# Attention of the inner block: exponents taken from the first scores, weights and features turned by DMA

**Profile.** One profiled execution on the slowest core, in us unless ns is written; L12 is line 12 of the kernel. 1 busy time (PEld: TensorE's weight loads), 2 busy tenths in 40 slices (PEclk: granted clock), 3 DMA queues, 4 the chain that ended last, 5 costly groups with the idle time before them and its releaser, 6 DMA issues.

```text
span 2121.1 us, 35509 instructions; the slowest of 8 cores (2100.4 to 2121.1 us)
## 1 busy us (share of the span) xinstructions
PE 1919.4 (90%) x13312; PEld 927.4 (44%) x13312; DVE 1016.3 (48%) x1859; ACT 860.8 (41%) x1419; POOL 852.1 (40%) x898
## 2 busy tenths in 40 slices
PE   2799999766899998999999999889998999999998
PEld 1355555423445454444444444445544444444443
DVE  1377777634887872222211213787883222224334
ACT  1478888644466662222111103466663121112211
POOL 3567777728776751110000015776770111001100
PEclk9899999877999999999999999999998999999999
DMA  9744344680200003774025340200001865027812
GB/s 178 177 82 88 88 88 97 109 106 28 55 19 17 19 11 60 108 115 58 8 40 80 53 90 6 53 21 14 20 16 31 121 102 79 18 40 139 152 60 99
DMA packets 177475, 145.63 MB, mean 69 GB/s; under 512 B 102508, under 2 KB 152172, under 8 KB 177312
## 3 DMA queue, kind: packets, MB, share of 16 engines
q0 software_dynamic: 63904, 88.56, 25.7%
q1 hardware_dynamic: 113408, 54.80, 11.8%
HBM read 167.40 MB, written 16.78 MB: 87 GB/s over the span
## 4 chain that ended last, share of the span: by engine, by line
PE 68%; DVE 17%; DMA 8%; POOL 3%; issue 2%; ACT 2%; SPq 0%; POOLq 0%; DVEq 0%; ACTq 0%
PE pX L999 9%; PE pJ L771 9%; PE pJ L999 6%; DVE cols L1296 5%; PE pJ L909 4%; PE pJ L979 4%; PE pJ L980 4%; PE pS L979 3%; PE tbf L980 3%; PE pS L980 3%; PE pX L980 3%; PE pX L979 3%; PE tr L979 3%; DMA w1bf<-w1p 3%; DMA o_pt<-o_p 3%
## 5 line engine op out<-in xcount | busy, mean ns | idle before, releaser
L513 POOL DMA_DIRECT2D w1bf<-w1p x44 | 40.5, 922 | 588.1 <-PE tbf L980 553.1
L1117 ACT ACTIVATE i_pt<-pX 128x768 bf16<-128x768 f32 (+2 forms) x232 | 159.2, 686 | 197.7 <-PE pX L863 185.4
L1296 DVE TENSOR_REDUCE cols<-pS 128x2 f32<-128x768 f32 (+2 forms) x232 | 184.2, 794 | 78.3 <-PE pS L837 73.7
L999 PE MATMUL pX<-w2bf,geglu 128*128 128x512 bf16 x880 | 199.6, 380 | 0.0
L1428 DVE SCALAR_TENSOR_TENSOR geglu<-pX,b1a_sb,gelu 128x512 bf16<-128x512 f32 x88 | 62.0, 747 | 267.2 <-PE pX L980 267.2
L1181 ACT ACTIVATE gelu<-pJ,b1g_sb 128x512 f32<-128x512 f32 x88 | 55.7, 684 | 291.2 <-PE pJ L980 291.2
L979 PE MATMUL pJ<-ln2T,w1bf 128*128 128x512 bf16 x352 | 139.9, 397 | 21.0 <-DMA w1bf<-w1p 16.3
L1181 ACT ACTIVATE gelu<-pS,b1g_sb 128x512 f32<-128x512 f32 (+1 forms) x88 | 55.7, 683 | 240.5 <-PE pS L980 240.5
L980 PE MATMUL pJ<-ln2T,w1bf 128*128 128x512 bf16 x352 | 139.8, 397 | 0.0
L1428 DVE SCALAR_TENSOR_TENSOR geglu<-tr,b1a_sb,gelu 128x512 bf16<-128x512 f32 (+1 forms) x44 | 33.0, 750 | 213.0 <-PE tbf L980 213.0
L979 PE MATMUL pS<-ln2T,w1bf 128*128 128x512 bf16 (+1 forms) x352 | 133.5, 379 | 0.0
(11 more groups left out here) (186 smaller groups left out, 4119.1 us busy)
## 6 DMA issues: line engine op xcount, KB each, us to landing
w1bf<-w1p POOLq DMA_DIRECT2D x40, 1024.0 KB, 11.0
w2bf<-w POOLq DMA_DIRECT2D x42, 256.0 KB, 11.8
x_scratch<-x_sb POOLq DMA_DIRECT2D x16, 512.0 KB, 3.8
x1b<-x_scratch SPq DMA_DIRECT2D x16, 512.0 KB, 4.6
h2B<-x_sb SPq DMA_DIRECT2D x32, 254.0 KB
out<-x_sb SPq DMA_DIRECT2D x15, 512.0 KB, 2.9
i_wqkv<-wqkv POOLq DMA_DIRECT2D x16, 384.0 KB, 11.4
x_sb<-x POOLq DMA_DIRECT2D x1, 4096.0 KB, 84.2
```

Of the source, the lines that this page charges most:

```text
L513: pool.dma_start(bass.AP(FB[l].w1[n % 2], 0, [[4096, 128], [512, 8], [1, gw]]), bass.AP(dram[f"w1p{l}"].tensor, w1_off[grp * 4][0], [[2 * ...
L999: last = pe.matmul(ps[:, 0:512], B.gg[0:kw, (ii * NHT + kk) * 128:(ii * NHT + kk) * 128 + 128], B.w2[0:kw, kk * D + n * 512:kk * D + n * 5 ...
L1117: act.activation(bass.AP(IB[e // NT].pt[n % 3], 0, [[768, 128], [384, 2], [1, w]]), bass.AP(pX, 0, [[1024, 128], [512, 2], [1, w]]), AF.Ex ...
L1296: dve.tensor_reduce(i_mxp[e % 2][u % 2][:, u // 2 * 2:u // 2 * 2 + 2], bass.AP(pS, 0, [[1024, 128], [512, 2], [1, w]]), AX.X, ALU.max)._wa ...
```

**Timings so far.**

| what | value |
|---|---|
| TensorE busy, whole span | 1919.4 us (90%) |
| VectorE, ScalarE, GpSimd busy, whole span | 1016.3, 860.8, 852.1 us |
| chain that ended last, by engine | TensorE 68%, VectorE 17%, DMA 8% |
| inner attention of layer 0, of layer 1 | about 480 to 810 us, about 1310 to 1630 us |
| ScalarE exponent, two halves of 256 or 384 columns (L1117) | 599, 811 ns |
| ScalarE copy of 128x128, of 128x512 bf16 out of PSUM (L1111) | 275, 604 ns |
| VectorE maximum over 512, over 768 columns (L1296) | 687, 946 ns |
| GpSimd product with the scales (L617), once a tile | 726 ns |
| transposing DMA of 128x768 in the outer attention, to landing | 2.5 us median, 6.6 us at most |

**Task.**

```python
h = shift_token(x)                         # second half of the features comes from the token before
q, k, v = split(h @ wqkv)                  # 8 heads of 64
q = l2norm(q) * qs; k = l2norm(k) * ksc
q, k = rotary_xpos(q, k)
sim = einsum('bhwid,bhwjd->bhwij', q * 8, k_of_this_and_the_previous_window)   # windows of 512
sim = where((i < j) | (i > j + 512) | (j == -1), -max, sim)
x = x + softmax(sim) @ v @ wo
...
x = x + (a * gelu(g)) @ w2 + b2            # a, g = split(layernorm(shift_token(x)) @ w1 + b1)
```

**Patch.**

- The keyed scores, the three-part negated maxima and their turn are gone. Scores are computed once, four blocks of a pair at a time, alternately into `pS` and `pX`; a fifth block (the diagonal) goes into a bank of its own, `dg`, the former bank of the turns.
- VectorE takes the negated maximum of the four blocks and of the diagonal and joins them; ScalarE takes the exponents with that as its bias, one instruction for each head and bank, and writes bf16 weights, query by key.
- A transposing DMA, issued by SyncE, turns the weights of a pair (128x1280); another turns the 128x1024 input features. The carried column of the shift moves to VectorE.
- The turns left to TensorE share the two projection banks. Each projection runs in one step instead of two.
- The product of rotation and scale moves from GpSimd to VectorE. The first two loads of w1 are issued in eight pieces each, one piece a step.

```diff
+    dg = tbf.ap().bitcast(F32)
...
-    ITURNS = {0: ("m0", 0), 1: ("qT", 1), 3: ("oT", -1), 4: ("m1", 0), 6: ("xT", 3), 7: ("kT", 2)}
-    IMAIN = {1: ("k", 2), 3: ("q", 2), 4: ("o0", -1), 5: ("o1", -1), 7: ("v", 2)}
...
-    IFIRST = {0: ("k", 2), 2: ("q", 2), 4: ("o0", -1), 5: ("o1", -1), 6: ("v", 2)}
...
+    ITURNS = {1: ("qT", 1), 3: ("oT", -1), 7: ("kT", 2)}
+    IMAIN = {0: ("k", 2), 2: ("q", 2), 4: ("o0", -1), 5: ("o1", -1), 6: ("v", 2)}
+
+    def i_scored(it, p):
+        return (it, p // 2 + 2) if p < 4 else (it + 1, p // 2 - 2)
+
+    def i_weighed(it, p):
+        return (it, (p - 3) // 2) if p >= 3 else (it - 1, 3)
+
+    def i_exponent(it, p):
+        return (it, p // 2 + 1) if p < 6 else (it + 1, 0)
...
             key = ITURNS[p][0], l * NT + it + ITURNS[p][1]
-            take_turn(key, it_done[key])
+            take_pj(key, it_done[key])
+        if p in IMAIN and ok(it + IMAIN[p][1]):
+            key = IMAIN[p][0], l * NT + it + IMAIN[p][1]
+            take_pj(key, ip_done[key])
...
+        def turn_inner_weights(e, pr):
+            n, w = 4 * e + pr, 2 * keys(e % NT)
+            B = IB[e // NT]
+            sp.wait_ge(iA_e, n + 1)
+            if n >= 3:
+                sp.wait_ge(iP_av, n - 2)
+            sp.dma_start(bass.AP(B.pt[n % 3], 0, [[1280, 128], [128, w], [1, 128]]), B.p[n % 3][:, 0:w * 128],
+                         transpose=True).then_inc(D_ip[n % 3], 16)
+
+        def turn_features(e):
+            B, t = IB[e // NT], e % NT
+            sp.wait_ge(iA_xb, e + 1)
+            if t >= 2:
+                sp.wait_ge(*(iP_pj, ip_no["v", e - 2] + 1))
+                sp.wait_ge(iV_c, e)
+            elif e == 0:
+                sp.wait_ge(oG_k, NT)
+            sp.dma_start(bass.AP(B.xT[e % 2], 16, [[8 * 144, 128], [144, 8], [1, 128]]), B.xb[:],
+                         transpose=True).then_inc(D_xT[e % 2], 16)
+
+        def inner_step(l, it, p):
...
-        def load_w1(l, tc, grp):
+        def load_w1(l, tc, grp, j=0, nj=8):
...
             gw = sum(lanes(grp))
             pool.dma_start(
-                bass.AP(FB[l].w1[n % 2], 0, [[4096, 128], [512, 8], [1, gw]]),
-                bass.AP(dram[f"w1p{l}"].tensor, w1_off[grp * 4][0],
-                        [[2 * HID, 128], [2 * HID * 128, 8], [1, gw]])).then_inc(D_w1[n % 2], 16)
+                bass.AP(FB[l].w1[n % 2], j * 512, [[4096, 128], [512, nj], [1, gw]]),
+                bass.AP(dram[f"w1p{l}"].tensor, j * 2 * HID * 128 + w1_off[grp * 4][0],
...
+            pool.wait_ge(iV_ab, e + 1)
...
             e = L + it + 2
-            if p == 1 and ok(it + 2):
-                pool.wait_ge(D_rot[it % 2], 16 * (e // 2 + 1))
-                if it == -2:
-                    pool.wait_ge(D_qs, 16 * (l + 1))
-                pool.tensor_tensor(B.ab[it % 2][:], B.rot[it % 2][:], B.qs[:], ALU.mult).then_inc(iG_ab, 1)
...
                 pool.wait_ge(*((A_nx, NT) if l == 0 else (fV_x, 2 * NT)))
-                load_w1(l, 0, 0)
-                load_w1(l, 0, 1)
+            if 0 <= k < 16:
+                load_w1(l, 0, k // 8, k % 8, 1)
...
+        def inner_scores(e, pr):
+
+            B, t, n = IB[e // NT], e % NT, 4 * e + pr
+            nk = keys(t)
+            e0, w = e - nk + 1, min(nk, 4)
+            ps = (pS, pX)[n % 2]
+            cutoff = min(w, 8 - e0 % 8)
+            runs = [(0, cutoff)] + ([(cutoff, w)] if cutoff < w else [])
+            if pr == 0:
                 pe.wait_ge(*it_done["qT", e])
                 pe.wait_ge(*it_done["kT", e])
+            if n == 0:
+                pe.wait_ge(oA_e, 8 * NT)
+            else:
+                if n >= 2:
+                    pe.wait_ge(iA_e, n - 1)
+                if n == 4 * NT + 1:
+                    pe.wait_ge(fV_x, 2 * NT)
             for a, z in runs:
                 for hh in range(2):
+                    hp, ko = hh * 64, pr * 1024 + (e0 + a) % 8 * 128
+                    pe.matmul(ps[:, hh * 512 + a * 128:hh * 512 + z * 128],
+                              B.qhT[e % 2][hp:hp + 64, pr * 128:pr * 128 + 128],
+                              B.khT[hp:hp + 64, ko:ko + (z - a) * 128], start=(a == 0), stop=False)
+            for hh in range(2):
+                o = hh * 512 + (0 if nk == 5 else nk - 1) * 128
+                last = pe.matmul(ps[:, o:o + 128], id16[:], (m_upi if nk == 5 else m_low)[:], start=False, stop=True)
             last.then_inc(iP_s, 1)
 
...
+        def inner_diagonal(e, pr, hh):
+
+            B, n = IB[e // NT], far(e, pr)
+            if hh:
+                pe.wait_ge(iP_d0, n + 1)
+            elif n == 0:
+                pe.wait_ge(*turned["oT", NT - 1])
+            else:
+                pe.wait_ge(iA_d, n)
+            hp, ko = hh * 64, pr * 1024 + e % 8 * 128
+            pe.matmul(dg[:, hh * 128:hh * 128 + 128], id16[:], m_low[:], start=(hh == 0), stop=False)
+            pe.matmul(dg[:, hh * 128:hh * 128 + 128], B.qhT[e % 2][hp:hp + 64, pr * 128:pr * 128 + 128],
+                      B.khT[hp:hp + 64, ko:ko + 128], start=False, stop=(hh == 1)).then_inc((iP_d0, iP_d)[hh], 1)
+
...
+        def inner_weigh(e, pr):
+            B, n = IB[e // NT], 4 * e + pr
+            nk = keys(e % NT)
+            e0 = e - nk + 1
+            pe.wait_ge(D_ip[n % 3], 16 * (n // 3 + 1))
+            if pr == 0:
                 pe.wait_ge(*ip_done["v", e])
+                if e % NT == 0:
+                    pe.wait_ge(iV_z, e // NT + 1)
+            if pr % 2 == 0 and n:
+                pe.wait_ge(iV_o, 2 * e + pr // 2)
             for hh in range(2):
                 co, h = ((pr % 2) * 2 + hh) * 65, 2 * pr + hh
+                for b in range(nk):
+                    vo, po = (e0 + b) % 8 * 520 + h * 65, (hh * nk + b) * 128
                     last = pe.matmul(tr32[:, co:co + 65], B.pt[n % 3][:, po:po + 128], B.v[:, vo:vo + 65],
+                                     start=(co == 0 and b == 0), stop=(co == 195 and b == nk - 1))
             last.then_inc(iP_av, 1)
...
+        def inner_project(k, e):
             B, t = IB[e // NT], e % NT
             ps = pJ[pj_bank[k, e]]
+            pe.wait_ge(*pj_before[k, e])
+            if k == "k":
+                pe.wait_ge(D_xT[e % 2], 16 * (e // 2 + 1))
...
+            if k in ("o0", "o1"):
+                for j in range(4):
+                    o = j * D + 512 * (k == "o1")
+                    last = pe.matmul(ps[:], B.oT[:, j * 128:j * 128 + 128], B.wo[:, o:o + 512],
+                                     start=(j == 0), stop=(j == 3))
+            else:
+                for j in range(8):
+
+                    x = j * 144 + 16 - (j >= 4)
                     o = j * 3 * INNER + "qkv".index(k) * INNER
...
+        def inner_exponent(e, pr):
+            n, nk, B = 4 * e + pr, keys(e % NT), IB[e // NT]
+            w = min(nk, 4) * 128
             if n >= 3:
+                act.wait_ge(D_ip[n % 3], 16 * (n // 3))
+            act.wait_ge(iV_m, n + 1)
+            if nk == 5:
+                for hh in range(2):
+                    ins = act.activation(B.p[n % 3][:, hh * 640 + 512:hh * 640 + 640], dg[:, hh * 128:hh * 128 + 128],
+                                         AF.Exp, bias=i_mx[e % 2][:, 2 * pr + hh:2 * pr + hh + 1])
+                ins.then_inc(iA_d, 1)
+            for hh in range(2):
+                o = hh * nk * 128
+                ins = act.activation(B.p[n % 3][:, o:o + w], (pS, pX)[n % 2][:, hh * 512:hh * 512 + w],
+                                     AF.Exp, bias=i_mx[e % 2][:, 2 * pr + hh:2 * pr + hh + 1])
+            ins.then_inc(iA_e, 1)
...
+        def inner_maxima(e, pr):
+
+            n, nk = 4 * e + pr, keys(e % NT)
+            out = (i_mxp[e % 2][0] if nk == 5 else i_mx[e % 2])[:, 2 * pr:2 * pr + 2]
+            ins = dve.tensor_reduce(out, bass.AP((pS, pX)[n % 2], 0, [[1024, 128], [512, 2], [1, min(nk, 4) * 128]]),
+                                    AX.X, ALU.max, negate=True)._wait_ge(iP_s, n + 1)
+            if nk == 5:
+                own.mark(ins)
             else:
+                ins.then_inc(iV_m, 1)
...
+        def inner_join(e, pr):
+
+            a, b, out = [m[:, 2 * pr:2 * pr + 2] for m in i_mxp[e % 2] + [i_mx[e % 2]]]
+            own.mark(dve.tensor_reduce(b, dg[:, 0:256].rearrange("p (a b) -> p a b", a=2), AX.X, ALU.max,
+                                       negate=True)._wait_ge(iP_d, far(e, pr) + 1))
+            dve.tensor_tensor(out, a, b, ALU.min)._wait_ge(V_self, own.n).then_inc(iV_m, 1)
 
...
+        def carry(e):
+
+            new, old = [bass.AP(IB[e // NT].xT[(e - d) % 2], 4 * 144 + o, [[8 * 144, 128], [144, 4], [1, 1]])
+                        for d, o in ((0, 15), (1, 143))]
+            if e % NT:
+                if e % NT > 1:
+                    dve.wait_ge(iP_pj, ip_no["v", e - 2] + 1)
+                dve.tensor_copy(new, old)._wait_ge(D_xT[(e - 1) % 2], 16 * ((e - 1) // 2 + 1)).then_inc(iV_c, 1)
             else:
+                dve.memset(new, 0.0).then_inc(iV_c, 1)
+
```

(228 more changed lines are left out.)

135 lines of the change are left out of this document (23 added, 112 removed).

**Outcome.** Faster: a run takes 1.4% less time than it did.

After the change the kernel takes 2093.7 us (median), against 2121.1 us for the kernel before, run beside it: a ratio of 0.9862 (95% interval 0.9841 to 0.9883), 1.4% faster. The forecast was 2005 us. In some executions the cores of one or both dies run at a lower granted clock and some per cent longer; the medians count all executions, the ratios and their intervals only the undisturbed ones.

A forecast was written before the change was run, and what follows sets the result against it. GpSimd was the floor at 13.5 us a full tile, with four coupled engines giving 15.7 us. Saving 103 us on 24 full tiles and 12 us on eight short ones, together 115 us, gave about 2005 us, range 1955 to 2055 us.

The forecast's parts named there:

- the faster tile of the inner attention: Inner attention: a full tile falls from 20.0 to 15.7 us, saving 24 x 4.3 us = 103 us.
- late transposes: Inner attention: turned weights arriving 2.4 us late at each of four pairs a full tile give 2183 us; held unlikely.
- five of eight steps: Inner attention: the schedule leaves this lag between exponent and weighting, one reason to hold late turned weights unlikely.
- The sum of the tile: Inner attention, full tile: TensorE about 13 us, VectorE 13.5, ScalarE near 12.5, GpSimd 13.5; 15.7 us expected.
- One term: ScalarE, inner attention: sixteen exponents a tile, eight of 512 columns (about 0.6 us) and eight of 128 (about 0.28 us).
- 115 us: Inner attention's total saving: 103 us from 24 full tiles and 12 us from eight short tiles.
- the sign of the forecast: Whole kernel: it becomes faster, chance 0.91, against 0.02 for the same and 0.07 for slower.
- the full tiles: Inner attention: 24 tiles, each 4.3 us shorter, 103 us together.
- a lower granted clock: TensorE: new gaps could lower its clock and eat a part of the gain; no size given.
- four balanced engines: Inner attention: four engines near 13 us a tile, coupled through two shared banks, miss the 13.5 us floor; 15.7 us expected.

**Why the prediction was wrong.**

The forecast was 2005 us by the faster tile of the inner attention; the kernel takes 2093.7 us, 1.4% less than before instead of 5.5%.

**Main cause.** A copy that both kernels make was not in the prediction. For eight tiles in each layer's attention, 127 token rows of a tile are moved down by one partition inside SBUF. Each of these copies takes about 12.5 us, in which one of the 16 DMA engines does all of its work (DMA share 0.06 to 0.07; its 127 packets run one at a time). In the inner attention of the kernel before nothing urgent stood behind it. The change puts the transposing DMAs of the softmax weights and the features behind it in the same queue, and they wait: TensorE idles 80.3 us before its weighting matmuls, and a tile with such a copy takes 20.1 to 20.7 us, no less than the 20.0 us before the change. The last ten tiles of layer 0, eight of them at the longer pace, take 203.8 us after the change and 199.7 us before it; with the copy split they take 163.2 us. With the copy issued as 112 and 15 rows the changed kernel takes 0.9384 of the time of the kernel before, about 1990 us; as 113 and 14 rows it takes 2076.7 us. The undivided copy costs the changed kernel about 100 us and the kernel before 23 us, there mostly in the feed-forward parts. Whether issuing the copy from another engine's queue would have spared the transposes was not run.

**The step that failed.** The prediction named late transposes as the way to a worse end and gave it a price (2.4 us at each pair, 2183 us), then dismissed it because the DMA engines were busy only 5% in the inner attention and five of eight steps lay between exponent and weighting. Both numbers are right and neither answers the question. Five percent is a mean over 16 engines: one engine busy without a break adds only 1/16 = 6%. And the lag of five steps, some 10 us at 15.8 us a tile, is shorter than 12.5 us. Where the prediction saw no wait worth pricing, the trace shows 18 waits for the weights, up to 9.6 us long, 80.3 us in all. The trace of the kernel before held the sign: SyncE's issue of the one row that follows the 127 (`h2B`, L434) took 4.1 to 4.3 us in three of the four tiles from 660 to 725 us, where a free one takes 0.65 us, and VectorE waited 21.2 us in all for the shifted rows.

```profile
662.02 4.12 SPq L434 DMA_DIRECT2D h2B<-x_sb  x1
...
682.01 0.66 SPq L434 DMA_DIRECT2D h2B<-x_sb  x1
...
703.28 4.26 SPq L434 DMA_DIRECT2D h2B<-x_sb  x1
...
723.64 4.05 SPq L434 DMA_DIRECT2D h2B<-x_sb  x1
```

**The sum of the tile was right.** Expected were 13 us of TensorE, 13.5 of VectorE, 12.5 of ScalarE, 13.5 of GpSimd and 15.7 us a full tile. With the copy split, these engines are busy 85.93, 88.24, 80.81 and 83.93 us in the stretch 600 to 700 us (PEld, 44.64, is TensorE's weight loads; 1.00 is the granted clock):

```profile
600.00:700.00 100.00, 85.93 (x768) 44.64 (x778) 88.24 (x174) 80.81 (x160) 83.93 (x77) 1.00 0.60 117
```

Times 15.83/100 that is 13.6, 14.0, 12.8 and 13.3 us. One term was small: an exponent of 512 columns took about 0.70 us and one of 128 columns 0.36 us in the kernel after, where the forecast put in 0.6 and 0.28 us; the sum for ScalarE came out close all the same. Between the two kernels, both with the copy split, the ratio is 0.9384/0.9892 = 0.949, 5.1% or about 107 us, where 115 us were forecast.

**Where the 34 us of the profiled executions came from, and the rest.** The table has the spans between the first recorded matmuls of the feed-forward parts, in us, each from the slowest core of its profile:

| | before | before, split | after | after, split |
|---|---|---|---|---|
| start to layer 0's feed-forward part | 817.3 | 812.1 | 807.9 | 761.6 |
| from there to layer 1's | 812.7 | 802.3 | 789.1 | 742.0 |
| from there to the end | 491.1 | 481.0 | 490.0 | 480.7 |
| span | 2121.1 | 2095.5 | 2086.9 | 1984.4 |

Of the 34 us the last ten tiles of the two layers gave next to nothing: they take 203.8 and 199.5 us after the change and took 199.7 and 200.3 us before. The gain comes from the tiles from the second to the sixth (9.6 and 9.9 us) and from the end of each attention, from the last tile's product `i_hk` to the feed-forward part (8.2 and 11.0 us); the remaining stretches together cost some 5 us. So the sign of the forecast was right, but not by the full tiles that made up most of its sum.

Of the 102 us between the last two columns 77 us lie in those last ten tiles of each layer (203.8 + 199.5 against 163.2 + 162.7 us), 13 us between the first matmul of layer 0's feed-forward part and its first w2 matmul (165.4 against 152.2 us), and 9 us in the last feed-forward part, which the change does not touch and where the split gains about the same in the kernel before.

**The clock.** The prediction allowed that a lower granted clock could eat a part of the gain. It did, as a consequence of the waits: the stretch 600 to 700 us has 0.88 after the change and 1.00 with the copy split, at less TensorE work per tile than before in both. So four balanced engines alone did not cost the clock in this stretch.

**Not the cause by itself.** The chain of waits of the changed kernel passes through VectorE, which waits 72.8 us in all for the shifted rows. Issuing the undivided copy six steps earlier took these waits to 21.1 us and the time only to 2082.8 us, with overlapping intervals; TensorE then waited 56.5 us for the weights and 33.3 us for the features. VectorE's wait is an effect of the same copy, and removing it alone gains little.

**What to carry to other kernels.**

Before an operation is moved to DMA, list what else goes through that queue and look at each copy's row count: a copy of 127 or 113 rows ran on one engine, one of 112 did not. A low mean DMA share proves nothing on latency; here a share that stayed at 0.06, or 1/16, for microseconds was one engine at work, and the transposes behind it in the queue waited for it. A wait that was harmless before a change must be priced again when the change puts urgent work behind it.

**What the runs showed of the hardware.**

- A copy of 127 rows of 2 KB inside SBUF took about 12.5 us on one DMA engine, its packets one every 80 ns at the median; in most windows of 1 us all transfers together made 10 to 29 GB/s. Split as 112 and 15 rows the packets took 1.3 us, up to 16 at a time.
- SyncE itself stalls behind it: the next issues took 3.9 us and 8.7 us for two, against 0.55 and 1.3 us each when no such copy is ahead. The slowest transpose took 22.4 us to land in the kernel after, 6.3 us with the split. The Trainium skill, page "DMA: Bandwidth & Descriptors", section "Queues, rings and completion order", says that each DMA engine takes the descriptors of one queue in their order, though a later one may finish its write first. The late landings agree.
- A wait costs twice. TensorE stood still from 689.6 to 693.8 us; the granted clock read 1.00 at 690 to 691 us and 0.50, that is 1.2 GHz, from 692 to 698 us, and was back at 1.00, 2.4 GHz, at 699 us. The projection of eight matmuls at 697.34 us took 2.43 us, where others took 1.89 us.
- A transposing DMA of 128x1280 landed in 3.3 us (median) with the copy split, beside 2.5 us for the smaller ones of the outer attention.
